# Causal attention: GpSimd sets the future keys' exponentials to zero in place of mask products

**Profile.** One profiled execution on the slowest core, in us unless ns is written; L12 is line 12 of the kernel. 1 busy time (PEld: TensorE's weight loads), 2 busy tenths in 40 slices (PEclk: granted clock), 3 DMA queues, 4 the chain that ended last, 5 costly groups with the idle time before them and its releaser, 6 DMA issues. The chain is left out here.

```text
span 1809.9 us, 33702 instructions
## 1 busy us (share of the span) xinstructions
PE 1634.1 (90%) x12767; PEld 848.5 (47%) x12767; DVE 1184.5 (65%) x2084; ACT 883.4 (49%) x1563; POOL 507.8 (28%) x567
## 2 busy tenths in 40 slices
PE   5799999797999996999997999688897999999997
PEld 3433333263333332555553445355554556666564
DVE  4688997466898955888865777798352233333377
ACT  3456776444567754666653666467321122222232
POOL 4535500162653001011101000188154111111155
PEclk9899999899999998999998999799898999999999
DMA  6011000110100001000001999843013763646344
GB/s 242 13 36 37 25 2 2 35 60 13 48 28 11 2 1 47 18 18 12 1 1 50 353 347 362 301 161 121 25 51 118 254 225 131 199 163 201 113 128 140
DMA packets 73648, 185.19 MB, mean 102 GB/s; under 512 B 11034, under 2 KB 14456, under 8 KB 71312
## 3 DMA queue, kind: packets, MB, share of 16 engines
q1 hardware_dynamic: 61728, 151.30, 23.7%
q0 software_dynamic: 9648, 29.12, 5.7%
q10 hardware_dynamic: 2112, 2.62, 0.4%
HBM read 193.33 MB, written 56.40 MB: 138 GB/s over the span
## 5 line engine op out<-in xcount | busy, mean ns | idle before, releaser
L838 ACT ACTIVATE attn_prob<-attn_ps_t 128x512 f32<-128x512 f32 x576 | 312.5, 595 | 162.3 <-PE attn_ps_t L786 160.9
L862 DVE TENSOR_REDUCE attn_mx<-attn_ps_s 128x2 f32<-128x1024 f32 (+3 forms) x304 | 342.6, 1162 | 41.0 <-PE attn_ps_s L767 39.0
L2160 PE MATMUL sparse_ps_g<-wgate,sparse_xT 128*128 128x352 f16 x1128 | 186.6, 316 | 1.6 <-DVE sparse_xT L2228 1.6
L799 PE MATMUL attn_ps_o<-attn_prob,V 128*32 128x256 f32 x2304 | 177.4, 390 | 0.0
L2243 DVE TENSOR_TENSOR sparse_hT<-sparse_ps_h,sparse_hT 128x384 f16<-128x384 f32 x47 | 26.2, 558 | 188.5 <-ACT sparse_hT L2208 188.5
L2160 PEld LDWEIGHTS sparse_ps_g<-wgate,sparse_xT 128*128 128x128 f16 x1128 | 111.1, 99 | 64.2 <-DVE sparse_xT L2228 2.1
L1294 PE MATMUL lin_ps_z<-arena,lin_xT 128*128 128x512 f16 x576 | 134.0, 383 | 1.0 <-DVE lin_xT L1430 0.6
L1013 PE MATMUL ffn_ps_fc<-wfcT,fxT 128*128 128x512 f16 x512 | 121.3, 387 | 4.3 <-PEq L110 4.3
L2214 ACT ACTIVATE y<-sparse_ps_y 128x512 f32<-128x512 f32 x47 | 28.1, 597 | 197.0 <-DMA y_d<-y 112.1
L1044 PE MATMUL ffn_ps_y<-wprojT,ffn_hT 128*128 128x512 f16 x512 | 119.1, 381 | 0.0
L786 PE MATMUL attn_ps_t<-arena,KT 64*128 64x256 f16 x1152 | 112.3, 273 | 6.8 <-ACT attn_prob L838 4.5
(11 more groups left out here) (325 smaller groups left out, 3140.6 us busy)
## 6 DMA issues: line engine op xcount, KB each, us to landing
wgate<-gate_d SPq DMA_DIRECT2D x47, 1408.0 KB
wdown<-down_d SPq DMA_DIRECT2D x47, 768.0 KB
lin_sp_raw<-in_L_ffn_w_gate_up_dram SPq DMA_DIRECT2D x56, 352.0 KB, 5.3
gate_d<-lin_sp_parts SPq DMA_DIRECT2D x56, 352.0 KB, 4.8
y_d<-y SPq DMA_DIRECT2D x47, 256.0 KB, 4.9
down_d<-lin_sp_parts SPq DMA_DIRECT2D x42, 256.0 KB, 5.4
lin_sp_raw<-in_L_ffn_w_down_dram SPq DMA_DIRECT2D x28, 256.0 KB, 5.8
wprojT<-in_L_ffn_w_fc_dram SPq DMA_DIRECT2D x8, 512.0 KB, 9.2
```

The costliest lines, as they stand in the source:

```text
L799: last = pe.matmul(ps_o[32 * jj:32 * jj + 32, 256 * half:256 * half + 256], V[:, kt, 4 * jg + jj, :], prob[(2 * q + jj // 2) % 4][:, half, ...
L838: act.activation(prob[g % 4][:, par, :, :], ps_t[:, (2 * g + par) % 3, :, :], ACT.Exp, scale=HD ** -0.5).then_inc(exp_done, 1)
L862: dve.tensor_reduce(mx[x % 2][:, c, :, at:at + per], ps_s[:, 2 * (r % 2):2 * (r % 2) + 2, 0:per * n].rearrange("p e (h k) -> p e h k", k=n ...
L2160: last = pe.matmul(ps_g[u][n][rows, :], xT[u][:, a, k, rows], w, start=(k == 0 and i == 0), stop=(k == KC - 1 and i == 2), skip_group_chec ...
```

**Timings so far.**

- median of three runs: 1813.05 us
- profiled execution, its own time: 1811.66 us
- span of its profile: 1809.9 us
- PE busy: 1634.1 us (90%)
- VectorE (DVE) busy: 1184.5 us (65%)
- ScalarE (ACT) busy: 883.4 us (49%)
- GpSimd (POOL) busy: 507.8 us (28%)
- mean granted TensorE clock: 0.968 of full speed

**Computes.**

```python
scores = jnp.einsum('bhqd,bhkd->bhqk', q, k) / jnp.sqrt(jnp.float32(hd))
causal = jnp.tril(jnp.ones((N, N), dtype=bool))
scores = jnp.where(causal[None, None], scores, -jnp.inf)
weight = jax.nn.softmax(scores, axis=-1)
out = jnp.einsum('bhqk,bhkd->bhqd', weight, v)
# later, in the feed-forward part:
gamma = jnp.mean(jnp.abs(w))
w_hat = jnp.sign(jnp.round(w / (gamma + EPS))) * gamma
```

**Patch.** In the 14 units from the third on, the mask products of the "t" scores are left out. Instead GpSimd sets the exponentials of future keys to zero in the probability buffer, once for each half of an issue, and the value products of the diagonal block wait for that and no more for the exponential alone. GpSimd's stream, which before held all pieces first, now follows the common order, with a piece behind the zeroing of its unit. The schedule model counts 0.72 us for one zeroing and no masks for those units. The mask products of the "s" scores stay.

```diff
@@ -220,6 +220,7 @@
 CHUNK = 2 * D
 CHUNKS = D * FF // (P * CHUNK)
 FIRST_UNIT = 3
+ZERO_FROM = 2
 EARLY = 2
 X_LOADS = [slice(0, 2), slice(2, 4), slice(4, TB)]
 
@@ -612,12 +613,16 @@
     rows_in, exp_end, v_end, o_end, sums_end = {}, {}, {}, {}, {}
     copy_end, residual_end, piece_end = {}, {}, {}
     COMPARE, PIECE_IN, BESIDE = 7.9, 4.0, 4.4
-    pool, met, turned = 0.0, {}, {}
+    ZERO = 0.72
+    pool, met, turned, zero_end = 0.0, {}, {}, {}
     ns = nt = nv = nc_ = ring = nx = nw = nn = ny = 0
     last = [max(q for q, (y, _) in enumerate(QUADS) if y == x) for x in range(len(UNITS))]
     while ns < len(scores) or nt < 2 * len(QUADS) or nv < 2 * len(QUADS) or nc_ < len(UNITS) or nw < TB or ny < CHUNKS:
         done = len(piece_end)
-        if done < CHUNKS and min(done + 1, CHUNKS - 1) + FIRST_UNIT in met and (done < 2 or done - 2 in turned):
+        x = done + FIRST_UNIT
+        if (done < CHUNKS and min(done + 1, CHUNKS - 1) + FIRST_UNIT in met and (done < 2 or done - 2 in turned)
+                and (x < ZERO_FROM or 4 * last[x] + 3 in zero_end)):
+            out.append(("p", done))
             piece_end[done] = pool = max(pool, met[min(done + 1, CHUNKS - 1) + FIRST_UNIT],
                                        met[done + FIRST_UNIT] + PIECE_IN, turned.get(done - 2, 0.0)) + COMPARE
         ready = []
@@ -638,6 +643,8 @@
         if nv < 2 * len(QUADS) and 2 * (nv // 2) + 1 < nt:
             x, kt = QUADS[nv // 2]
             when = exp_end[4 * (nv // 2) + 2 + nv % 2]
+            if kt == UNITS[x][0] and x >= ZERO_FROM:
+                when = zero_end[4 * (nv // 2) + 2 + nv % 2]
             if kt == 0 and nv % 2 == 0 and x:
                 when = max(when, o_end.get(x - 1, 1e9))
             if nv % 2 == 0 or nv // 2 < last[x] or x < 2 or x - 2 in sums_end:
@@ -684,12 +691,14 @@
             ring, nc_, mode = ring + 1, nc_ + 1, "full"
         if kind == "t":
             x, kt = QUADS[nt // 2]
-            masked = kt == UNITS[x][0]
+            masked = kt == UNITS[x][0] and x < ZERO_FROM
             pe = when + KEYS + 8 * MASK * masked + SWITCH * (masked or mode != "row")
             for par in range(2):
                 free = v_end[2 * ((nt - 4) // 2) + 1] if nt >= 4 else 0.0
                 act = max(act, pe + FILL, free) + EXP
                 exp_end[2 * nt + par] = bank[(2 * nt + par) % 3] = act
+                if kt == UNITS[x][0] and x >= ZERO_FROM:
+                    zero_end[2 * nt + par] = pool = max(pool, act) + ZERO
             out.append(("t", nt))
             nt, mode = nt + 1, "row"
         if kind == "v":
@@ -745,7 +754,7 @@
         ln = LayerNorm(f, m, "ln", 1e-5)
         raw = [f.sb(f"raw{u}", [P, CHUNK], F32) for u in range(2)]
         tern = [f.sb(f"tern{u}", [P, CHUNK], F16) for u in range(2)]
-        neg_done, tern_done = f.sems("neg_done tern_done")
+        neg_done, tern_done, zero_done = f.sems("neg_done tern_done zero_done")
 
         with f.block() as block:
             @block.tensor
@@ -775,8 +784,9 @@
                         if kt == 0 and g % 2 == 0:
                             pe.wait_ge(mt_in[x % 2], 64 * (x // 2 + 1))
                         after(pe, exp_done, 2 * g - 1)
+                        masked = kt == qt and x < ZERO_FROM
                         for par in range(2):
-                            if kt == qt:
+                            if masked:
                                 pe.matmul(ps_t[:, (2 * g + par) % 3].rearrange("p i (a q) -> p (i a) q", q=P), m.identb[:, :],
                                           mask_k.to_broadcast([P, 4, P]), start=True, stop=False, skip_group_check=True)
                         for i in range(2):
@@ -785,14 +795,17 @@
                                 s = slice(64 * par, 64 * par + 64)
                                 last = pe.matmul(ps_t[:, (2 * g + par) % 3, i, :], KT[s, j, kt * P:(kt + 1) * P],
                                                  QT[s, 2 * j:2 * j + 2, qt * P:(qt + 1) * P],
-                                                 start=kt != qt, stop=True, skip_group_check=True)
+                                                 start=not masked, stop=True, skip_group_check=True)
                                 if i == 1:
                                     last.then_inc(t_done, 1)
                     if kind == "v":
                         q, half = a[0] // 2, a[0] % 2
                         x, kt = QUADS[q]
                         qt, jg = UNITS[x]
-                        pe.wait_ge(exp_done, 4 * q + 3 + half)
+                        if kt == qt and x >= ZERO_FROM:
+                            pe.wait_ge(zero_done, 4 * (x - ZERO_FROM) + 3 + half)
+                        else:
+                            pe.wait_ge(exp_done, 4 * q + 3 + half)
                         if kt == 0 and half == 0:
                             after(pe, o_evac, x)
                         for jj in range(4):
@@ -927,8 +940,22 @@
                     rows = ternary_rows(d, b, c)
                     pool.dma_start(raw[u][:, :].rearrange("p (n k) -> p n k", n=rows.shape[1]), rows).then_inc(m.piece_in[u], 16)
 
-                unrolled(CHUNKS, [(0, load), (1, chunk)])
+                load(0)
                 for kind, *a in ORDER:
+                    if kind == "p":
+                        c, = a
+                        if c + 1 < CHUNKS:
+                            load(c + 1)
+                        chunk(c)
+                    if kind == "t":
+                        g, = a
+                        x, kt = QUADS[g // 2]
+                        if kt == UNITS[x][0] and x >= ZERO_FROM:
+                            for par in range(2):
+                                pool.wait_ge(exp_done, 2 * g + par + 1)
+                                tile = prob[g % 4][:, par, :, :].rearrange("p i (a q) -> p (i a) q", q=P)
+                                pool.affine_select(tile, tile, [[0, 4], [1, P]], ALU.is_ge, 0.0, base=0,
+                                                   channel_multiplier=-1).then_inc(zero_done, 1)
                     if kind == "w":
                         ln.root(pool, a[0], a[0] % 2)
 
```

**Effect.** The kernel needs nearly the same time, 0.25% less.

The changed kernel takes 1807.25 us (median of 12 runs, 1804.57 to 1809.58) against 1812.89 us for the kernel before in 12 runs beside it. The ratio is 0.9975, with a 95% interval of 0.9967 to 0.9984: 3 to 6 us faster. The forecast was 15 us.

What follows compares the result with a forecast made beforehand. Attention was taken as bound by TensorE and VectorE side by side, VectorE's row maxima capping the gain. 1813 less 20 us of mask products realised plus 5 us of GpSimd waits gave 1798 us, range 1785 to 1814.

Steps and rivals of the forecast that it cites:

- The removed work: TensorE's diagonal pairs of heads: two mask products each delay the products behind by 0.54 us; 56 issues, 30 us removed.
- The share that survives VectorE: Scoring phase: of 30 us removed from TensorE, perhaps two thirds come back through two score banks, counted as 20 us.
- the cap: Scoring phase: VectorE's row maxima limit the use of TensorE's saving; VectorE idles about 2.6 to 3.5 us of every 30.
- The charge for the zeroing: 112 GpSimd selections between exponential and value products: mostly hidden, 5 us charged for waits, the end of each batch included.
- the 1.07 to 1.43 us supposed: GpSimd: upper estimate for one 128x512 selection, half of the 2.13 and 2.86 us that pieces take for 1024 elements.
- collisions with the 7.9 us weight pieces: GpSimd: pieces now follow their unit's selections, next diagonal 6 to 15 us later, so collisions would be few and early.
- The way to a slower kernel: TensorE stands about 1.5 us at 28 diagonals, more behind pieces: 42 us against 30 saved, near 1825 us; slower 0.15.

**Why the prediction missed the size of the gain.**

The forecast was 1798 us, from 30 us of mask products removed, 20 us of them realised, and 5 us of waits for GpSimd. The kernel came to 1807.25 us against 1812.89 us, ratio 0.9975. It lies within the forecast range of 1785 to 1814 us and on the forecast side, but the gain is about 5 us, not 15.

**Main cause.** Two things take the 30 us back, one behind the other. First, VectorE's row maxima: VectorE is busy 89% of the scoring phases already (from the first unit's maxima to the last unit's), and the score banks are full when TensorE comes early. With the mask products left out and nothing in their place the kernel took 1798.97 us, 13.0 us less than before; with VectorE reducing half of the keys the same removal was worth 23.6 us (1804.60 to 1781.02). Second, the zeroing itself: putting it in took the time from 1798.97 to 1807.25 us, 8 us, since the value products of each diagonal block come later and TensorE's next products stand behind them in its stream. By the ratios of the runs these are 14.5, 21.7 and 10 us in place of 13.0, 23.6 and 8.

**The removed work was right.** The diagonal issues start 1.11 us apart and no longer 1.65 us, so 0.54 us each and 30 us in all left TensorE's order. With VectorE's load halved, and TensorE no longer waiting for the DMA that lands the maxima in the query tile, 26.7 us of them arrived (1801.27 to 1774.62 us), and 25.3 of the 26 us that lie in the scoring phases.

**The share that survives VectorE was the first wrong term.** The prediction named the cap and then took two thirds, 20 us, from VectorE's average idle time of 2.6 to 3.5 us in 30. (The two stretches that it read show 2.6 and 2.9 us.) The term measured 13.0 us, 10 to 19 us by its interval. Average idle time is no stock to draw from. In the second half of the scoring phases, where VectorE was busy 90 to 91%, 2.8 of 17.3 us of mask products came back with nothing in their place (3.8 us in the old order); in the first half, where it was busy 85%, 9.7 us came back where 8.6 us of mask products had gone (5.0 us in the old order). At the one diagonal block looked at closely, score products for the unit after next stand around it, and VectorE was busy 6.16 of 6.60 us in the kernel before and ran 5.75 us without a gap in the changed one. TensorE's weight loads waited 42.8 us for score banks in the changed kernel, 21.8 us before. Behind VectorE stands a second limit that the prediction did not name: with halved maxima the wait for the landing of the maxima held back another 6 us of the scoring.

**The charge for the zeroing was the second wrong term.** 5 us were charged and 8 us measured (10 us by the ratios; the interval, about 5 to 15 us, reaches down to the charge, so this miss is less sure than the first). One zeroing took 0.64 us and not the 1.07 to 1.43 us supposed: its length was too high, and its place in the chain was priced too low. About half of the cost lies at the two ends of batches, which are 5.1 us shorter without it: in each, the copy of the last products comes 3.00 us after the last exponential in place of 0.81 us, which makes 4.4 us. The prediction looked for collisions with the 7.9 us weight pieces on GpSimd; at the end it was a 0.55 us layer norm root ahead of the zeroing in GpSimd's order, which itself waited for VectorE. That another place for this root would win the time back was not tried.

**The way to a slower kernel did not come.** The prediction named 1825 us for the case that a zeroing takes 1.4 us, twice what the order supposes. It took 0.64 us, and the order supposes 0.72 us. The new order was not a loss either: with the masks out and no zeroing it took 1798.97 us, the old order 1800.82 us.

**The rows that priced the two operations.** A zeroing took 0.64 us for 512 elements a partition, 1.25 ns each; VectorE's reduction of 1024 took 1.22 us, 1.19 ns each. The Trainium skill, in "GPSIMD Engine Reference", section 4.1 "Engine selection", has one-input elementwise work on GpSimd at roughly line rate and two-input work about twice as slow as on VectorE. The trace agrees for the zeroing. The two comparisons of a weight piece have one input each as well and took 2.86 us for 1024, 2.79 ns each, so for them the measurement differs from the page and decides: that row was a poor base for the estimate. Halving the 1024 elements of a reduction cut it from 1.22 to 0.69 us, and the reductions were the limit that held back 7 to 11 of the 30 us. The Trainium skill, in "VectorE: DVE Perf Modes", section "Rules for kernel authors", says of a reduction on the hot path "Expect 1×" and to consider restructuring; no run here measured a reduction at another rate.

**What to carry to other kernels.**

When two engines that feed each other are each about 90% busy, price a removal by the stretch it lies in: look whether the buffers behind it are full there, and do not multiply by an average idle share. Moving work to an idle engine pays for its latency wherever its consumer has nothing else to do meanwhile, here most clearly at the end of a stage, and a small waiting instruction ahead of it in the new engine's order can cost more than its own length (a root of 0.55 us stood ahead of a zeroing that began over 1 us late). A test that relieves one limit while another stays in place can hide the first: with VectorE reducing half of the keys the change was worth 2.5 us with the zeroing in the kernel and 23.6 us without it.

**What the runs showed that was not expected.**

The zeroing, which decides for every element by its place whether to keep it, took 0.64 us for 128x512 single precision numbers in place, less than half of what a plain comparison on the same engine took for each element (2.86 us for 1024). The two limits covered each other: removing the zeroing was worth 8 us with full row maxima and 21 us with VectorE reducing half of the keys (10 and 18 us by the ratios). In the scoring phases alone it was 4.8 and 11.3 us; the rest lies in the tails, where with halved maxima the granted clock also differed (0.91 with the zeroing, 1.00 and 0.97 without). And the wait for the DMA that lands a unit's maxima in the query tile, 3.35 us where it was measured, cost next to nothing in the kernel before (1812.24 us without it, ratio 1.0003), where the order has other work for TensorE meanwhile.
